# Head outputs of a recurrent mix formed with channels on partitions, with their variances from a block matrix and root, scale and shift on ScalarE

## The diff under test

- `inside` and `across` exchange the two operands of every product, so that a head's output comes out with its channels on partitions (64 of them in one half of the bank) and 128 tokens along the columns.
- ScalarE squares and copies the two banks; a product with a 128 x 128 matrix (1/64 within a head, 0 elsewhere) gives each channel its head's variance. ScalarE takes the root of variance + 0.00064, VectorE the reciprocal and the product with the output, ScalarE applies scale and shift per partition, and VectorE multiplies by the gate.
- Gates are formed with channels on partitions. The gate products of one group and the rate products of the next are issued alternately, each in two halves of 256 columns, the rate on partitions 0 to 63 and the gate on 64 to 127.
- The transposes of the gated output, the sums and scalings on VectorE, and GpSimd's gate products and power are gone. `xTr` gets a buffer of its own. The head channels of Wo, ln_g, ln_b and gate_w2 are loaded in an order that fits.

```diff
@@ -1256,21 +1256,16 @@
                     dve.wait_ge(state_done, states(g) + 2 * chunks(g))
                     dve.sem_inc(free[fills["U", g][0]], 1)
 
-                def spread(g):
-                    drained(dve, "Y0", g)
-                    drained(dve, "Y1", g)
-                    c(dve.tensor_reduce(var[:, :], heads(Y2), AX.X, ALU.add))
-                    c.settle()
-                    hold(dve, rvar_ready, g)
-                    dve.tensor_scalar(mvar[:, :], var[:, :], 1.0 / N, 0.00064, ALU.mult, ALU.add).then_inc(var_ready, 1)
+                def normal(g):
+                    dve.wait_ge(dev_ready, g + 1)
+                    c(dve.reciprocal(Y2[:, :, :], Y2[:, :, :]))
+                    c.settle()
+                    dve.tensor_tensor(Y[:, :, :], Y[:, :, :], Y2[:, :, :], ALU.mult).then_inc(yr_ready, 1)
 
                 def gated(g):
-                    dve.wait_ge(yg_ready, g + 1)
-                    dve.wait_ge(rvar_ready, g + 1)
-                    c(dve.tensor_tensor(heads(Y2), heads(Y), rvar[:, :].unsqueeze(2).to_broadcast([P, GQ * H, N]),
-                                        ALU.mult))
-                    c.settle()
-                    dve.tensor_tensor(Y2[:, :, :], Y2[:, :, :], Gb[:, :, :], ALU.add).then_inc(yr_ready, 1)
+                    dve.wait_ge(affine_ready, g * 2 + 2)
+                    filled(dve, "O1", g - 1)
+                    dve.tensor_tensor(yg[:, :, :], Y2[:, :, :], G[g % 2][:, :, :], ALU.mult).then_inc(yg_ready, 1)
 
                 def add_out(g, a):
                     if g >= XOUT:
...
@@ -1427,21 +1422,21 @@
                         mix_in(F, 9)
                     if live(X) and not live(K):
                         differences(X)
-                    if live(K):
-                        spread(K)
                     factors(L, 4)
                     keep(L, 5)
                     if live(K) and not live(L):
-                        gated(K)
+                        normal(K)
                     if live(R):
                         choose(R)
                     factors(L, 5)
                     keep(L, 6)
                     if live(K) and live(L):
-                        gated(K)
+                        normal(K)
                     factors(L, 6)
                     if live(R) and live(L):
                         places(R)
+                    if live(K):
+                        gated(K)
                     if live(X):
                         for m in range(2):
                             mix_in(X, m)
...
@@ -1494,28 +1489,6 @@
                 def root_route(g):
                     hold(pool, rown_ready, g)
                     root(g, rmv, rrstd, rshift, rmv_ready, rshift_ready, roots[ROUTE, g])
-
-                def root_spread(g):
-                    pool.wait_ge(var_ready, g + 1)
-                    hold(pool, yr_ready, g)
-                    pool.tensor_tensor(rvar[:, :], mvar[:, :], minus_half[:, :], ALU.pow).then_inc(rvar_ready, 1)
-
-                def shift_gates(g):
-                    drained(pool, "G0", g)
-                    drained(pool, "G1", g)
-                    hold(pool, yr_ready, g)
-                    pool.tensor_tensor(Gb[:, :, :], G[g % 2][:, :, :], ln_b[:, :].unsqueeze(1).to_broadcast([P, GQ, D]),
-                                       ALU.mult).then_inc(gates_ready, 1)
-
-                def scale_gates(g):
-                    pool.tensor_tensor(G[g % 2][:, :, :], G[g % 2][:, :, :],
-                                       ln_g[:, :].unsqueeze(1).to_broadcast([P, GQ, D]),
-                                       ALU.mult).then_inc(gates_ready, 1)
-
-                def gate(g):
-                    pool.wait_ge(y_ready, g * 2 + 2)
-                    pool.wait_ge(gates_ready, g * 2 + 2)
-                    pool.tensor_tensor(Y[:, :, :], Y[:, :, :], G[g % 2][:, :, :], ALU.mult).then_inc(yg_ready, 1)
 
                 def scatter(g, qs):
                     w = g % RING
...
@@ -1551,12 +1524,6 @@
                             mix_add(F, m)
                     if live(X):
                         root_in(X)
-                    if live(K):
-                        shift_gates(K)
-                        scale_gates(K)
-                    if live(K) and not live(L):
-                        gate(K)
-                        root_spread(K)
                     if live(Z):
                         scatter(Z, (0,))
                     if live(X) and live(K):
...
@@ -1625,14 +1589,25 @@
                     t.then_inc(rown_ready, 1)
 
                 def outputs(g):
-                    hold(act, yr_ready, g)
-                    turned(act, YG, g - 1)
+                    hold(act, yg_ready, g)
                     for h in range(2):
                         filled(act, f"Y{h}", g)
-                        src = bank(f"Y{h}", g)[:, :].rearrange("p (a n) -> p a n", n=N)
-                        at = lambda t: heads(t).rearrange("p (a h) n -> p a h n", h=2)[:, :, h, :]
-                        act.copy(at(Y), src).then_inc(y_ready, 1)
-                        drains(act.activation(at(Y2), src, ACT.Square), f"Y{h}", g)
+                        act.activation(Y2[:, h, :], bank(f"Y{h}", g)[:, :], ACT.Square).then_inc(y_ready, 1)
+                        drains(act.copy(Y[:, h, :], bank(f"Y{h}", g)[:, :]), f"Y{h}", g)
+
+                def deviations(g):
+                    turned(act, VAR, g)
+                    drained(act, "Y0", g)
+                    drained(act, "Y1", g)
+                    act.activation(Y2[:, :, :], PT[:, :, :], ACT.Sqrt, bias=S.eps[:, 1:2]).then_inc(pt_free, 1)
+                    untied(act, VAR, g)
+                    act.sem_inc(dev_ready, 1)
+
+                def affine(g):
+                    act.wait_ge(yr_ready, g + 1)
+                    for h in range(2):
+                        act.activation(Y2[:, h, :], Y[:, h, :], ACT.Identity, bias=ln[:, 1, h:h + 1],
+                                       scale=ln[:, 0, h:h + 1]).then_inc(affine_ready, 1)
 
                 def logits_across(g):
                     filled(act, "L", g)
...
@@ -1678,9 +1653,10 @@
                     for a in range(2):
                         rows_out("V", a, V, g)
 
-                def gates(g, a):
+                def gates(g, h):
                     hold(act, yg_ready, g - 1)
-                    rows_out("G", a, G, g)
+                    filled(act, f"G{h}", g)
+                    drains(act.copy(G[g % 2][:, h, :], bank(f"G{h}", g)[:, :]), f"G{h}", g)
 
                 def decays(g):
                     drained(act, "WA", g)
...
@@ -1733,25 +1709,26 @@
                     if live(K):
                         outputs(K)
                     if live(R) and not live(L):
-                        filled(act, "O1", K - 1)
+                        filled(act, "L", R - 1)
                         untie(ROUTE, R, xTr[:, :, :])
                     if live(R):
                         logits_across(R)
                     if live(F):
                         values(F)
+                    if live(K):
+                        deviations(K)
+                    if live(F):
                         queries(F)
                     if live(R):
                         shares(R)
                     if live(X):
                         low(X, "LA", lora[:, :])
+                    if live(K):
+                        affine(K)
                     if live(L):
                         assemble_left(L)
                     if live(X):
                         low(X, "LG", lorag[:, :])
-                    if live(K):
-                        filled(act, "O1", K - 1)
-                        filled(act, "L", R)
-                        untie(YG, K, ygT[:, :, :])
                     if live(L):
                         assemble(L)
 
...
@@ -1828,9 +1805,12 @@
                     pe.wait_ge(rown_ready, g + 1)
                     turn(ROUTE, g, lambda q, k: row[g % RING][:, q, k * P:(k + 1) * P], by_channel)
 
-                def turn_out(g):
-                    pe.wait_ge(yr_ready, g + 1)
-                    turn(YG, g, lambda q, k: Y2[:, q, k * P:(k + 1) * P], by_channel)
+                def variances(g):
+                    pe.wait_ge(y_ready, g * 2 + 2)
+                    hold(pe, pt_free, turns[VAR, g])
+                    for h in range(2):
+                        t = pe.matmul(PT[:, h, :], same_head[:, :], Y2[:, h, :], start=True, stop=True)
+                    t.then_inc(pt_full, 1)
 
                 def updates(g):
                     untied(pe, KRT, g)
...
@@ -1852,8 +1832,8 @@
                         for q in range(GQ):
                             for r in range(2):
                                 cs = slice(r * P + h * N, r * P + h * N + N)
-                                t = pe.matmul(b[:, q * P + r * N:q * P + r * N + N], Af[:, h * 8 + r * GQ + q, :],
-                                              V[g % 2][:, q, cs], start=(q == 0 and r == 0), stop=False,
```

(111 more changed lines are left out.)

## The program it belongs to

```python
g = jnp.tanh(xg @ gate_w1) @ gate_w2
w = time_decay + jnp.tanh(xw @ decay_w1) @ decay_w2
wdec = jnp.exp(-jnp.exp(w))
y = _wkv6(r, k, v, wdec, u)          # y_t = r_t (S + u k_t v_t);  S = wdec_t S + k_t v_t, one S per head
yh = y.reshape(B, T, H, N)           # H = 4, N = 64
mu = yh.mean(-1, keepdims=True)
var = yh.var(-1, keepdims=True)
yn = ((yh - mu) / jnp.sqrt(var + 0.00064)).reshape(B, T, C) * ln_g + ln_b
return yn * g @ Wo
```

## Baseline

| | |
|---|---|
| time, median of 3 | 3042.39 us (3040.68 to 3042.76) |
| span of the profiled execution | 3041.6 us |
| TensorE busy (matmul) over the span | 2764.8 us, 91% |
| VectorE / ScalarE / GpSimd busy | 1997.8 / 1575.5 / 1265.8 us |
| mean granted TensorE clock | 0.980 of full speed |
| one ScalarE table load at the start of the mix (L1688) | 1.28 us, the only one in 1180 to 1830 us |
| one step of the mix | 50.8 us (the same rate product starts at 1599.56 and again at 1650.35) |
| GpSimd in one step: two gate tables, gate times output, power -0.5 | 2.36, 2.37, 2.87, 3.38 us |

### One profiled run, no edit

How to read it: one execution, slowest core, us unless ns; L and a number is a source line. 1 busy time by engine, 2 the same in 40 slices (tenths; PEclk the granted TensorE clock), 3 DMA queues, 4 the chain that set the end, 5 groups by cost and what they waited for, 6 DMA issues and landing times. The chain is left out here.

```text
span 3041.6 us, 63629 instructions
## 1 busy us (share of the span) xinstructions
PE 2764.8 (91%) x21994; PEld 2212.3 (73%) x21994; DVE 1997.8 (66%) x4620; ACT 1575.5 (52%) x2733; POOL 1265.8 (42%) x1072
## 2 busy tenths in 40 slices
PE   6536999999999995899999999984999999999997
PEld 6535888888888883466666666663888888888886
DVE  5545666666666652688989898864666666566664
ACT  5424666666665652344444444432666656656663
POOL 2671322322222223457777777753222222232233
PEclk9999999999999997999999999997999999999998
DMA  9925545545544526201111111014455445445444
GB/s 343 334 94 116 91 81 89 94 77 88 95 78 86 96 33 222 98 16 44 35 53 33 54 33 55 26 38 116 82 89 95 77 86 95 79 86 94 80 70 149
DMA packets 540965, 281.28 MB, mean 92 GB/s; under 512 B 397591, under 2 KB 503131, under 8 KB 540480
## 3 DMA queue, kind: packets, MB, share of 16 engines
q1 hardware_dynamic: 478624, 202.67, 26.8%
q0 software_dynamic: 57888, 75.16, 14.6%
q10 hardware_dynamic: 4224, 0.52, 0.1%
HBM read 150.83 MB, written 146.41 MB: 98 GB/s over the span
## 5 line engine op out<-in xcount | busy, mean ns | idle before, releaser
L763 POOL DMA_INDIRECT acc_a<-ae_ob,ae_to x160 | 260.8, 1630 | 675.0 <-ACT ae_ob L712 623.0
L763 POOL DMA_INDIRECT acc_b<-be_ob,be_to x150 | 242.7, 1618 | 637.3 <-ACT be_ob L712 578.7
L730 ACT ACTIVATE be_h<-be_pH,b 128x512 f32<-128x512 f32 (+1 forms) x384 | 236.8, 617 | 359.2 <-PE be_pH L657 337.5
L730 ACT ACTIVATE ae_h<-ae_pH,b 128x512 f32<-128x512 f32 (+1 forms) x384 | 236.7, 616 | 342.1 <-PE ae_pH L657 324.1
L1478 POOL TENSOR_TENSOR m_xf<-m_tmp,m_xT 128x512 f32<-128x512 f32 x160 | 174.9, 1119 | 151.6 <-DVE m_tmp L1185 85.1
L1529 POOL DMA_INDIRECT slots_b<-m_row,m_sidx x128 | 143.1, 1118 | 109.3 <-issue 106.2
L1788 PEld LDWEIGHTS m_PP<-m_RP,m_KS 64*64 64x64 f32 x6656 | 115.6, 134 | 87.5 <-issue 86.4
L464 POOL DMA_INDIRECT slots_a<-ar_row,ar_sidx x128 | 126.0, 984 | 99.7 <-issue 73.8
L1788 PE MATMUL m_PP<-m_RP,m_KS 64*64 64x64 f32 x6656 | 130.0, 221 | 26.5 <-DVE m_A L1215 26.3
L657 PE MATMUL ae_pH<-ae_xT0h,ae_w_0h 128*128 128x512 f32 (+1 forms) x256 | 87.8, 343 | 69.3 <-DVE ae_xT0l L839 65.5
L1185 DVE SCALAR_TENSOR_TENSOR m_tmp<-m_B,m_ch,m_xx 128x512 f32<-128x512 f32 x160 | 114.0, 741 | 48.8 <-PE m_B L1895 38.5
(11 more groups left out here) (347 smaller groups left out, 9007.8 us busy)
## 6 DMA issues: line engine op xcount, KB each, us to landing
ae_stage<-in_w SPq DMA_DIRECT2D x64, 512.0 KB, 3.6
be_stage<-in_w SPq DMA_DIRECT2D x64, 512.0 KB, 3.5
slots_a<-empty SPq DMA_DIRECT2D x5, 4160.0 KB, 25.0
slots_b<-empty SPq DMA_DIRECT2D x5, 4160.0 KB, 31.6
ae_xq<-slots_a SPq DMA_DIRECT2D x252, 64.0 KB, 2.7
be_xq<-slots_b SPq DMA_DIRECT2D x252, 64.0 KB, 2.7
ar_xin<-in_x SPq DMA_DIRECT2D x16, 512.0 KB, 10.0
m_xin<-acc_a SPq DMA_DIRECT2D x16, 512.0 KB, 4.6
```

The lines of the kernel that those rows point to most:

```text
L730: t = act.activation(dst[:, 0:SIZES[b]], pH[c % 2][:, 0:SIZES[b]], ACT.Gelu, bias=S.b1[:, bass.ds(i * (2 * FC) + (u * FC + f), 1)])
L763: pool.indirect_dma_start(S.acc[tag][:, :], bass.IndirectOffsetOnAxis(ap=to[m][:, q:q + 1], axis=0), ob[m][:, q, :], None, bounds_check=T ...
```

## On the chip

The kernel now needs 3.7% more time.

The changed kernel takes 3156.43 us (median of 4, 3151.07 to 3160.56) against 3042.57 us for the kernel before on the same chip: ratio 1.0368, 95% interval 1.0354 to 1.0382. It is 114 us slower; 3005 us had been predicted.

The account below looks back on a forecast made before the run. TensorE and VectorE were both taken as nearly full in the mix; VectorE's 43 us plus 5 idle would set a step of about 48.3 us. Saving 2.4 us in some 15.5 steps, 37 us, gave 3005 us, range 2965 to 3055.

Parts of the forecast that it names:

- TensorE needs about 4 us less work per step: In the mix, shorter output, state, rate and gate products and no transposes, against an added variance product: net about 4 us less.
- The reciprocal takes 2 to 4 ns more per element, about 4 us: On VectorE, read from 178 ns on 4 elements, some 10 ns over its neighbours: about 4 us for 1024.
- The idle of VectorE stays at its usual 5 us: In each mix step, VectorE does 43 us of work plus its usual 5 us of idle, setting about 48.3 us.
- The longer chain in front of the output product delays it by 1 to 2 us, and this is counted in the idle: Root, reciprocal, product, affine and gate before the output product delay it by 1 to 2 us, counted in VectorE's idle.
- GpSimd's gate work stretched VectorE's instructions, 4 us can be credited: Some VectorE decay products wait out long GpSimd instructions, 1139 ns against 760; without that gate work 4 us were credited.
- Table loads of 1.3 us lie in ScalarE's slack: On ScalarE, root and exponential alternate, two table loads of 1.3 us per step, mostly in its slack.
- With a cheap reciprocal, a step near 47 us and 2985 us in all: If VectorE's reciprocal costs one plain pass, the mix step is near 47 us and the time 2985 us.
- The strongest way to the other side: VectorE's reciprocal costs eight passes, near 9.9 us; 48.5 us plus 5 idle, about 3080 us; slower by over 0.2%: 0.18.

## Looking back

### Why the prediction was wrong

The main cause is the length of one VectorE instruction. The change takes a reciprocal of a full 128 x 1024 tile in every step, and it lasts 6.54 us. Replaced by a product of the same size (1.21 us) in the same place, the kernel took 3054.57 us, 1.0027 of the kernel before, instead of 3156.43 us, 1.0368; added alone to the kernel before, it brought 3200.81 us, ratio 1.0510. TensorE waits 7.18 us for VectorE in front of the output product, and 1.86 us when the reciprocal is a product. After the 7.2 us wait TensorE works at a granted clock of 0.50, and the first output product takes 3.78 instead of 1.99 us; with otherwise useless products in the wait the clock stayed up and the kernel took 3126.95 us, so about 29 of the 114 us are the clock's.

The steps of the prediction one by one:

- *TensorE needs about 4 us less work per step.* About right. In the timelines the inner output products went from 3.68 to 1.97 us and the state products from 2.00 to 1.10 us. Rate and gate products went from about 4.2 us (1.05 to 1.06 us apart, four times) to about 2.1 us (twice 1.06). The variance product takes 1.72 us (1599.63 to the next product's start at 1601.34) in place of about 1.0 us for the transposes. Sum: 1.7 + 0.9 + 2.1 - 0.7 = 4.0 us. By busy time it is a little less: in two steps TensorE was busy for 98.69 us before and for 93.17 us with the reciprocal as a product, of which 1.65 us are lower clock, so 3.6 us less per step.
- *The reciprocal takes 2 to 4 ns more per element, about 4 us.* This term was mis-sized. It was read off a reciprocal of 4 elements, 178 ns, by its 10 ns over other instructions of that size. The 1024 columns took 6537 ns: with the 178 ns of the small one, (6537 - 178) / 1020 = 6.2 ns per element, where a product takes 1224 / 1024 = 1.2 ns. At that slope four elements are 25 of the 178 ns; the rest does not grow with the tile, and a difference of 10 ns between kinds of instructions there did not show the slope. The Trainium skill, page "VectorE: DVE Perf Modes", section "First, the fixed hardware budget", says that the reciprocal is an iterated divide with a repeat count of 8. The trace agrees that it is no plain pass; the measured ratio to a product of the same size is 5.3, so the repeat count is not to be read as eight such passes.
- *The idle of VectorE stays at its usual 5 us.* This was the larger miss. The usual idle was itself 6.1 us (12% of 51.0), and the forecast's 43 and 5 us give 48.0, not 48.3, a slip of little weight. VectorE's busy time came out at 0.805 x 57.8 = 46.5 us per step, against 43 us forecast, of which 2.5 us are the reciprocal. Its idle time is 11.3 us, not 5. Even with the reciprocal as a product it is 9.6 us (busy 81.2% of 51.2 us, which is 41.6 us). Adding a busy time and a habitual idle time does not give a step in which two engines hand work back and forth. While VectorE inverts, TensorE stands, and while TensorE catches up at the lower clock, VectorE stands: the addition of the output product waited 0.81 us for TensorE before and 2.65 us in the change.
- *The longer chain in front of the output product delays it by 1 to 2 us, and this is counted in the idle.* Here the step failed. The reciprocal was added to VectorE's busy time but not to this delay. TensorE had 0.23 us of wait there before; with a product in the reciprocal's place it waited 1.86 us, as forecast for the chain, and with the reciprocal 7.18 us. The 2.3 us that the lower clock then cost (3.78 in place of 1.99 us for the first output product, 1.62 in place of 1.13 for the mix product behind it) were in no term.
- *GpSimd's gate work stretched VectorE's instructions, 4 us can be credited.* The mechanism was there; for these two kinds of instruction the size is 3 us: the two kinds of decay products fell from 1139 and 945 ns to 820 and 759 ns, six of each per step, 6 x (0.32 + 0.19). But little of it reached the end of the step. VectorE's waits for level products of TensorE grew from 28.9 to 62.0 us in the same 600 us of trace.
- *Table loads of 1.3 us lie in ScalarE's slack.* Right. Root and exponential alternate with two loads of 1283 ns per step, and with the root replaced by a function that needs no load the kernel took 3151.88 us, ratio 1.0356, within the interval of the change. The Trainium skill, page "ScalarE: Activation LUTs", section "Table sets: the hidden batching unit", says that exponential and root lie in different sets and cost two loads in turn, about 5.3 us. The trace agrees with the two loads, but each takes 1.28 us and the next instruction starts within 0.02 us behind it, so the two cost 2.6 us together.
- *With a cheap reciprocal, a step near 47 us and 2985 us in all.* Wrong too, and that is the second lesson. With the reciprocal as a product the step took 51.2 us, as in the kernel before. What TensorE saved went into new waits: 1.86 us before the output product, behind the chain root, product, affine, gate; 1.35 us for VectorE's mix instruction before the combined rate and gate products; 0.84 us for a level; and, in every second step, 1.65 us of lower clock in the output product. Some smaller ones of 0.2 us stand beside them, and waits of 1.61 and 0.23 us of the kernel before are gone. In all TensorE's idle time in two steps grew from 3.85 to 9.20 us, so that 2.7 us of waits and 0.8 us of clock per step are new, against 3.6 us saved. Why each of these waits arose, and how much each part of the change would give back by itself, was not tried: the longer chain, and rate and gate products that need both their banks at once, are the likely reasons.
- *The strongest way to the other side* was seen, a reciprocal of eight passes, 9.9 us, and 3080 us. The sum given for it is right to 0.4 us (39 + 9.9 is 48.9, not 48.5). The direction came by that way, at a smaller price of the instruction and a larger one of the step, because the clock's share and the mutual waiting were not in the sum. Its 9.9 us were 3.4 too many and its idle of 5 us was 6.3 too few, so two errors in part cancel in its 3080 us.

A reciprocal placed where it delays none of the output chain (the product in the chain, the reciprocal as VectorE's last instruction, into a tile nobody reads) cost no less: 3192.04 us, ratio 1.0471, and 8.8 us of step over the kernel with the product alone, of which about 3.9 us are waiting and most of the rest lower clock. So the wait for the output is only where the loss shows; the step grew by more than VectorE's instruction did at both places tried. Only those two were tried, and whether a shorter reciprocal (on fewer elements, as one per head and token) would turn the change into a gain stays open.

### What to carry to other kernels

Cost an instruction by its slope, not by a small example: before a full-size tile goes through an operation that the kernel so far uses on a few elements only, find its time at full size, here 5.3 times that of a product. In a loop in which TensorE and another engine hand work back and forth, a long single instruction of the other engine can add its whole length to the loop and, if TensorE stands meanwhile, the lower clock of what follows: here 5.3 us more of VectorE cost 6.6 us of step, and VectorE's 12% of spare time hid none of it. A saving of TensorE's busy time is worth what it leaves after the new waits: about 4 us saved per step came back as 0.

### What the runs showed of the hardware

- The reciprocal of 128 x 1024 float32 elements took 6.53 to 6.55 us on VectorE in five kernels, in place and between tiles; on 4 elements 178 ns, a product of 128 x 1024 1.22 us.
- After 7.2 us without work TensorE got 0.50 of its clock for the next 3.8 us, so that the first output product took 1.9 times as long; 6.28 us of products with no use, followed by 0.99 us of idle, kept it at 1.00.
- After the same wait of 1.86 us the same product took 1.99 us in one step and 3.64 us in the next. The length of the last wait alone does not decide the clock; what else does was not isolated.
- A table load took 1283 ns on ScalarE, with the next instruction 0.01 to 0.02 us behind it; two per step left out did not change the time (3151.88 against 3156.43 us, intervals overlapping).
